# Residual rows of a causal attention made in the attention stage instead of the projection before it

**Profiler page.** One profiled execution on the slowest core, in us unless ns is written; L12 is line 12 of the kernel. 1 busy time (PEld: TensorE's weight loads), 2 busy tenths in 40 slices (PEclk: granted clock), 3 DMA queues, 4 the chain that ended last, 5 costly groups with the idle time before them and its releaser, 6 DMA issues. The chain is left out here.

```text
span 2334.7 us, 58035 instructions
## 1 busy us (share of the span) xinstructions
PE 1692.6 (72%) x18220; PEld 1098.5 (47%) x18220; DVE 1594.4 (68%) x3058; ACT 1323.7 (57%) x2431; POOL 790.7 (34%) x1492
## 2 busy tenths in 40 slices
PE   3669999985554788888651697464799999751997
PEld 2424444444433455555451586232344444351886
DVE  7769999978966677777541132897799999652332
ACT  3658888882332676676510243476688888720443
POOL 4411111113444555555447254122111111055344
PEclk9779999998966899999955799787799999955999
DMA  5643333321224222222112565334332232142441
GB/s 164 211 95 106 112 102 111 105 77 48 68 93 140 71 77 81 78 77 80 33 53 102 184 228 177 104 126 127 82 81 80 81 80 78 32 138 86 125 119 53
DMA packets 254089, 237.29 MB, mean 102 GB/s; under 512 B 82307, under 2 KB 221663, under 8 KB 253968
## 3 DMA queue, kind: packets, MB, share of 16 engines
q1 hardware_dynamic: 242640, 210.73, 31.4%
q0 software_dynamic: 11328, 25.04, 3.1%
HBM read 142.13 MB, written 94.73 MB: 101 GB/s over the span
## 5 line engine op out<-in xcount | busy, mean ns | idle before, releaser
L1018 DVE TENSOR_REDUCE plain_neg<-plain_max 128x4 f32<-128x1024 f32 x512 | 607.3, 1219 | 91.0 <-PE plain_max L808 88.6
L1135 ACT ACTIVATE plain_prob<-plain_exp 128x1024 f32<-128x1024 f32 x512 | 510.0, 1022 | 55.8 <-PE plain_exp L897 49.6
L1018 DVE TENSOR_REDUCE causal_neg<-causal_max 128x6 f32<-128x768 f32 x256 | 238.8, 954 | 96.3 <-PE causal_max L815 95.0
L910 PE MATMUL plain_exp<-plain_prob,plain_vst 128*9 128x256 f32 x4096 | 271.6, 383 | 30.6 <-ACT plain_prob L1135 30.3
L1090 POOL TENSOR_TENSOR plain_msp<-plain_neg,plain_nil 128x16 bf16<-128x16 f32 x128 | 28.2, 220 | 679.7 <-DVE plain_neg L1018 679.7
L808 PE MATMUL plain_max<-kept_kst,kept_qst 48*128 48x256 bf16 x2048 | 193.6, 279 | 88.9 <-DVE plain_neg L1018 49.2
L1135 ACT ACTIVATE causal_prob<-causal_exp 128x768 f32<-128x768 f32 x256 | 196.9, 809 | 69.3 <-PE causal_exp L897 67.1
L897 PE MATMUL plain_exp<-kept_qst,kept_kst 50*128 50x256 bf16 x2048 | 200.8, 274 | 5.6 <-DMA kept_qst<-plain_mrow 4.2
L1099 POOL TENSOR_SCALAR_AFFINE_SELECT causal_prob<-causal_prob 128x512 f32<-128x512 f32 x256 | 162.3, 634 | 0.0
L910 PEld LDWEIGHTS plain_exp<-plain_prob,plain_vst 128*9 128x9 f32 x4096 | 87.5, 90 | 145.2 <-ACT plain_prob L1135 64.4
L808 PEld LDWEIGHTS plain_max<-kept_kst,kept_qst 48*128 48x128 bf16 x2048 | 77.3, 95 | 147.8 <-DVE plain_neg L1018 76.8
(11 more groups left out here) (306 smaller groups left out, 3708.5 us busy)
## 6 DMA issues: line engine op xcount, KB each, us to landing
kept_qst<-qk_stacks SPq DMA_DIRECT2D x192, 96.0 KB
kept_kst<-qk_stacks SPq DMA_DIRECT2D x192, 96.0 KB
e_wx<-w_experts SPq DMA_DIRECT2D x35, 514.5 KB
qk_stacks<-plain_parts SPq DMA_DIRECT2D x32, 384.0 KB, 2.6
kept_qst<-qk_stacks SPq DMA_DIRECT2D x192, 64.0 KB
kept_kst<-qk_stacks SPq DMA_DIRECT2D x192, 64.0 KB
qk_stacks<-cosine_parts SPq DMA_DIRECT2D x32, 384.0 KB, 2.6
slots<-plain_empty SPq DMA_DIRECT2D x16, 645.0 KB, 3.3
```

The source lines that it names most:

```text
L910: i = nc.tensor.matmul(place[32 * g:32 * g + VW, q0:T], vst[:, k, kt, h, :], prob[:, h // 2, h % 2, T * kt:T * kt + T - q0], start=kt == 0 ...
L1018: nc.vector.tensor_reduce(neg[:, k % 2, :, :, p].rearrange("p t x -> p x t"), scores, AX.X, ALU.max, negate=True).then_inc(s_read, 1)
L1135: nc.scalar.activation(prob[:, p, :, 0:SW], exp_ring[EXP_AT[p]][:, :, 0:SW], ACT.Exp, scale=SCALE)\
```

**Old kernel.**

- time, median of 3 runs: 2339.08 us (2338.49 to 2341.52)
- the profiled execution: its time, its span: 2336.71 us, 2334.7 us
- busy over the span: PE, DVE, ACT, POOL: 1692.6, 1594.4, 1323.7, 790.7 us
- 527 to 642 us (queries projection): PE, DVE, ACT, POOL busy: 59.97, 101.15, 37.85, 45.80 us of 115
- 752 to 1150 us (causal attention): PE, DVE, ACT, POOL busy: 326.23, 293.78, 269.93, 219.23 us of 398

**Task.**

```python
x = x + _L0_attn_ref(_layernorm(x), ...)
h = _layernorm(x)                          # the argument x of _L0_ffn_ref
# in _L0_ffn_ref, on h:
h = h + mla_attention(rmsnorm(h, norm1_w), Wq, Wdkv, Wuk, Wuv, Wo, ln_g, ln_b)
h = h + moe(rmsnorm(h, norm2_w), ...)

def rmsnorm(x, w, eps=1e-06):
    return w * (x * jax.lax.rsqrt(jnp.mean(x * x, axis=-1, keepdims=True) + eps))
# mla_attention: queries and a 64-wide latent from rmsnorm(h), keys and values
# from the layer-normed latent, rope, causal softmax over 16 heads of 8, @ Wo.T
```

**Change tried.** In the queries projection the rows `m.y` are no longer written. `rr` is multiplied once by `rstd` over all rows, and one instruction a row makes `xn` from `m.x`. In the causal attention a new function makes one row of `m.y` in each unit, on VectorE, between the third and the fourth maximum; `add_output` waits for the two rows of its sequence.

```diff
@@ -197,7 +197,6 @@
 
         FIRST_PART = 3 if keys else 0
         STORES = 1 + has_v
-        ordered = sem("ordered")
 
         if plain or rope:
             wq = sb("wq", [P, D])
@@ -318,6 +317,8 @@
                 dve.wait_ge(r_root, 1)
                 nc.vector.reciprocal(rr[:, :], rr[:, :]).then_inc(r_made, 1)
                 dve.wait_ge(r_made, 4)
+                nc.vector.tensor_tensor(rr[:, :], rr[:, :], rstd[:, :], ALU.mult).then_inc(r_made, 1)
+                dve.wait_ge(r_made, 5)
 
             def row_of(a, n):
                 return a[:, bass.ds(n, 1), :].rearrange("p o d -> p (o d)")
@@ -330,20 +331,13 @@
                     dve.wait_ge(turned, b - XN + 1)
                 for t in range(TT):
                     n = n0 + t
-                    mean, inv = stat[:, bass.ds(n, 1), 0], rstd[:, bass.ds(n, 1)]
-                    dst, row = row_of(m.y, n) if queries else xn[:, u % XN, t, :], row_of(src, n)
+                    mean, inv = stat[:, bass.ds(n, 1), 0], (rr if queries else rstd)[:, bass.ds(n, 1)]
+                    dst, row = xn[:, u % XN, t, :], row_of(src, n)
                     if plain:
 
                         dst = dst.rearrange("p (d x q) -> p d x q", x=2, d=HD)
                         row = row.rearrange("p (q x d) -> p d x q", x=2, d=HD)
-                    nc.vector.tensor_scalar(dst, row, mean, inv, ALU.subtract, ALU.mult)\
-                        .then_inc(ordered if queries else normed, 1)
-                if queries:
-                    for t in range(TT):
-                        n = n0 + t
-                        dve.wait_ge(ordered, b * TT + t + 1)
-                        nc.vector.tensor_scalar(xn[:, u % 2, t, :], row_of(m.y, n), rr[:, bass.ds(n, 1)], None, ALU.mult)\
-                            .then_inc(normed, 1)
+                    nc.vector.tensor_scalar(dst, row, mean, inv, ALU.subtract, ALU.mult).then_inc(normed, 1)
 
             def multiplied_rope(j, u):
                 b = j * RING + u
@@ -692,7 +686,7 @@
         t_ready, inverted, t_read = sem("t_ready"), sem("inverted"), sem("t_read")
         ot_ready, ot_out = sem("ot_ready"), sem("ot_out")
         proj_ready, added = sem("proj_ready"), sem("added")
-        masked, biased = sem("masked"), sem("biased")
+        masked, biased, row_made = sem("masked"), sem("biased"), sem("row_made")
         bias = None if causal else m.out_bias if m.serial == 1 else m.proj_bias
         PIECES = ((qst, 0, 0, 3), (qst, 0, 3, 2), (qst, 0, 5, 1), (kst, 3, 0, 3), (kst, 4, 3, 2), (kst, 5, 5, 1))
         STACK_DMAS, MROW_DMAS = 2 * len(PIECES) + 2, 2
@@ -1035,10 +1029,20 @@
                                         rec[:, :, :].unsqueeze(3).broadcast_to([P, TT, H, HD]), ALU.mult)\
                     .then_inc(t_read, 1)
 
+            def residual_row(j, k):
+
+                n = j * (BATCHES * TT) + k
+                one = bass.ds(n, 1)
+                y, x = (a[:, one, :].rearrange("p o d -> p (o d)") for a in (m.y, m.x))
+                nc.vector.tensor_scalar(y, x, m.x_stat[:, one, 0], m.x_rstd[:, one], ALU.subtract, ALU.mult)\
+                    .then_inc(row_made, 1)
+
             def add_output(j, k):
 
                 b = j * BATCHES + (k - 1) // 2 - 1
                 dve.wait_ge(proj_ready, b + 1)
+                if causal:
+                    dve.wait_ge(row_made, (b + 1) * TT)
                 if bias is not None:
                     dve.wait_ge(biased, b + 1)
                 x = resid[:, bass.ds(b * TT, TT), :]
@@ -1064,6 +1068,8 @@
                         moments(j, k)
                     if p == 1 and has_normalize(j, k):
                         normalize(j, k)
+                    if p == 2 and causal and has_unit(j, k, 0):
+                        residual_row(j, k)
                 if has_output(j, k):
                     add_output(j, k)
             steps(dve, step)
```

**Predicted.** VectorE was taken to bound the queries projection. From 2339 us, 25 came off there and 11 were added in the causal stage (8 of delay, 3 for GpSimd), giving 2325 us, between 2312 and 2337.

**After the run.** New time over old: 0.9921, so faster.

The changed kernel took 2321.37 us (median of three runs, 2320.13 to 2321.87), against 2339.08 us before: 17.7 us less, a ratio of 0.9921 with a 95% interval from 0.9898 to 0.9943. The prediction was 2325 us, between 2312 and 2337. Three runs are few: fifteen later runs of the kernel before had a median of 2336.6 us, and the two profiled executions differ by 14.8 us.

The account below looks back on a forecast made before the run.

Parts of the forecast that it names:

- What the pair held VectorE for comes back, 0.80 us a batch.: Queries projection: removing the second row pair from VectorE gives back nearly all of its 0.80 us in each batch.
- 32 x 0.80, I count 25 us.: Queries projection: 32 batches at 0.80 us make 25.6 us of gain, counted as 25.
- Even units take their row for nothing, odd units pass its time on to TensorE.: Causal stage: even rows fit VectorE's 0.50 us idle time; odd rows of 0.33 us postpone TensorE's next scores.
- 0.25 us of delay a step, 8 us, and 3 us more for GpSimd.: Causal stage, odd units: 32 x 0.25 = 8 us of delay, plus 3 us allowed for rows slowed beside GpSimd's mask.
- the slack: Causal stage, odd units: about 0.1 us, subtracted from a row's 0.33 us before TensorE's next scores are postponed.
- The strongest other side: Causal stage: odd rows wait for GpSimd's mask, fourth maximum late 0.85 us, 27 us, total 2341 us; within 0.2% given 0.13.

**Why the prediction was right, point by point.**

The main cause. In the queries projection VectorE has no idle time in the steady part, and the change takes one pair of row instructions out of each of its 32 batches (one sequence each). A batch went from 3.07 to 2.27 us, and the stage from 104.9 to 82.5 us: 22.4 us less. About half of the 0.80 us a batch was the pair's work, and half was VectorE standing still beside GpSimd. The causal attention, where the same rows are made now, became 6.4 us longer; 4.9 us of that are shown to be the rows'. The median went from 2339.08 to 2321.37 us.

- **"What the pair held VectorE for comes back, 0.80 us a batch."** Right. It is the pair's time on the queue, and not the chain from one pair to the other: with both pairs kept and the second one reading the input directly, the kernel took 2340.41 us against 2336.6, no gain (ratio 1.0008, 0.9998 to 1.0018).
- **"32 x 0.80, I count 25 us."** Too much; 22.4 us were measured. 27 batches in the middle of the stage gained 0.80 us each (from 547.23 to 630.11 us before, 82.88 us, and from 546.87 to 608.07 after, 61.20: 21.7 us). In the first batches VectorE waits for TensorE's first products, 1.68 us before the first rope product already in the kernel before, so a shorter VectorE gains little there; start and end together gave 0.7 us. The bound of the steady part was carried to the ends of the stage.
- **What the 0.80 us consists of** was not said. Two rows of the kernel before show it, VectorE's pair at the stage's start and GpSimd's subtraction in a steady batch:

  ```profile
  538.12 0.47 DVE L345 TENSOR_SCALAR queries_xn<-kept_rows,queries_rr 128x128 f32<-128x128 f32 x2
  ...
  581.06 0.71 POOL L300 TENSOR_TENSOR queries_parts<-queries_rest,queries_parts 128x256 bf16<-128x256 f32 x1 [0.81 <-ACT queries_parts L624]
  ```

  The pair alone took 0.47 us at the start of the stage, where GpSimd was idle, and 0.88 us in the steady part, where GpSimd's subtraction ran from 581.06 to 581.77 and the second row, of 0.27 us elsewhere, lasted 0.67 us, until GpSimd was through. With that subtraction put behind the rows, and nothing else changed, a batch took 2.69 us and the kernel 2327.19 us against 2336.6. So about half of the removed 0.80 us was work and half standing still.
- **"Even units take their row for nothing, odd units pass its time on to TensorE."** Right. A sequence takes two units, an even and an odd one, and each makes one row between VectorE's third and fourth maximum. Three maxima ran back to back in odd units, and TensorE's next scores wait for the last one. A step of two units went from 12.16 to 12.33 us. With the odd row moved ahead, behind the first maximum, VectorE has as much to do and the step is 12.16 us again and the kernel takes 2316.18 us, so the even row costs the step nothing; with the rows made in both stages the projection is unchanged, the step is 12.33 us and the kernel takes 2344.09 us against 2336.6.
- **"0.25 us of delay a step, 8 us, and 3 us more for GpSimd."** Too much in both terms, against 6.4 us measured. (0.33 less 0.1 is 0.23, or 7.4 us; it had been rounded up.) The odd row takes 0.25 us of the queue and not its duration of 0.34, as the next maximum starts before the row has ended; less the slack, 0.17 us a step are left (0.14 in some steps, 0.21 in others). 29 steps make 4.9 us. The other 1.5 us lie ahead of the steady steps (29.1 us before, 753.8 to 782.88; 30.6 after, 731.7 to 762.28) and are not shown to be the rows': a kernel that makes no rows in this stage took 30.8 us there (755.3 to 786.10), at a mean granted TensorE clock of 0.61 in that stretch, where it was 0.66 before and 0.59 after the change. And GpSimd did not stretch the odd row, which took 0.34 us in every step: when it started at 928.90, the masking instruction that GpSimd had under way was within 0.1 us of its end, and two instructions that GpSimd started while the row ran (928.96, 929.10) did not lengthen it. Beside one that ran on, the even row was stretched to 0.42 us, where VectorE idles anyway.
- **The strongest other side**, a row that waits for all of GpSimd's masking and delays the fourth maximum by 0.85 us, did not occur: the row started where one mask was almost through and the next had not begun. Its mechanism is real: with the odd row moved behind the first maximum it took 0.55 us beside one of GpSimd's masking instructions (the row from 922.08 to 922.63, the mask from 921.91 to 922.55).

The two oversized terms lie on opposite sides, 2.6 us too much gain and 4.6 us too much loss. The mechanism was right; that the sum came within 4 us is in part luck.

The Trainium skill, "SBUF — State Buffer", section "Who interferes with whom", says that `tensor_scalar` can enter modes in which VectorE holds the port pair that it shares with GpSimd, that whichever instruction issues first keeps the pair to its end, and that `tensor_reduce` on this chip never contends. By that rule the second row waits until GpSimd has ended, and the trace agrees: 0.67 us instead of 0.27, ending 0.08 us behind it; the maxima kept 947 to 962 ns beside GpSimd's masking in every kernel here. Whether the row ran in such a mode no run here shows.

**What to carry to other kernels.**

An instruction pair's price on a busy engine is read from the start of the pair to the start of the next work, and compared with the same pair where the neighbour engine is idle; the difference is a stall, and here moving the neighbour's instruction brought it back as well. When work moves to another stage, what it costs there is decided by its place in the order and not by the engine's share: a row between two instructions that ran back to back delayed the next engine, the same row one wait earlier was free though it took longer. Steady savings are multiplied by the steps that are really bound by that engine, without those at the stage's start and end.

**What had not been expected of the hardware.**

A row instruction on VectorE of 0.34 us held its queue for 0.25 us only: the next reduction, on other data, started 0.25 us behind it. In these two stages the stall beside GpSimd was seen only on instructions whose inputs and output all lie in SBUF: the row of the removed pair took 0.27 or 0.67 us, and the residual row in the causal stage 0.34 us, or up to 0.63 with the odd row moved, while the rope products, whose first input is in PSUM, took 0.41 us whether GpSimd worked beside them (from 570.03 and from 570.36 after the change, GpSimd from 570.12 to 570.80) or not (from 581.77 before).

The stall also goes both ways, and some of it is left. VectorE's subtraction in the projection (`queries_rest`, both inputs in SBUF) takes 0.69 us in a steady batch and ends 0.28 us behind the addition that GpSimd had started before it. Once in the kernel before it started 0.09 us ahead of that addition: it took 0.42 us, and GpSimd's addition 0.91 instead of 0.72.

```profile
579.53 0.72 POOL L295 TENSOR_TENSOR queries_qk<-queries_a 128x256 f32<-128x256 f32 x1 [0.82 <-DVE queries_a L354]
579.84 0.69 DVE L412 TENSOR_TENSOR queries_rest<-queries_qk,queries_parts 128x256 f32<-128x256 f32 x1
...
633.87 0.42 DVE L412 TENSOR_TENSOR queries_rest<-queries_qk,queries_parts 128x256 f32<-128x256 f32 x1
633.96 0.91 POOL L295 TENSOR_TENSOR queries_qk<-queries_a 128x256 f32<-128x256 f32 x1
```

After the change the subtraction still takes 0.70 us. So about 0.28 of the 2.27 us of a batch look like standing still too; no run here moved that subtraction or the addition.
